# Routing shares of a mixture of experts read over 128 partitions, and sixteen position-row transfers

### What is the reference?

```python
x = x + layernorm(attention0(layernorm(x)))      # 4 x 1024 x 256, 16 heads of 16, causal
x = x + layernorm(experts(layernorm(x)))         # 16 experts, 176 features, top 4 of each of 256 tokens
x = x + layernorm(attention1(layernorm(x)))      # causal, with position bias slope * (key - query)
x = x + layernorm(x @ binarized(weight).T + bias)

# experts, for the 256 tokens of the first rows; every other token gets 0 from it
h = silu(x @ gate[e].T) * (x @ up[e].T)          # for each chosen expert e
out[token] += (h @ down[e].T) * topk_weight[token, e]
```

### What does the change do?

The routing indices and weights are read over 16 partitions, one for each expert, ahead of the second half of x. VectorE makes the 16 x 256 shares in two operations after it has normalised the first half of x, and they are stored in DRAM. For each chunk a transfer (two where a chunk spans two experts: 36 in all) reads them back over the 128 feature partitions, and counts among the chunk's weights. The share matmuls, the turning and the copy of the shares and GpSimd's part are gone. The position rows go in 16 transfers instead of 32. Shares of chunks 0 to 5 are read during attention 0, those of 6 to 10 with the weights and ahead of the position rows, the rest with their weights.

```diff
+EARLY_SHARES, LATE_SHARES = 6, 16
...
+            share_dram=nc.dram_tensor("shares", [NE, MT_TILES * P], F32).ap(),
...
-        t["pos_k"] = sb("pos_k", [P, DC, PAIRS, S], BF16)
+        t["pos_k"] = sb("pos_k", [P, DC, S // C, PAIRS, C], BF16)
...
-        t["expert_owners"] = place(t["scratch"], PARTS * NE, [CHUNKS * P], BF16)
-        t["expert_shareT"] = place(t["scratch"], PARTS * NE, [tokens], BF16)
+        t["expert_shares"] = [place(t["scratch"], P, [tokens]) for _ in range(EARLY_SHARES)]
+        t["expert_shares"] += [t["kT"][:, 0].rearrange("p a s -> p (a s)")[:, n * tokens:(n + 1) * tokens] if n < 8 else
+                               t["kT"][:, 1].rearrange("p a s -> p (a s)")[:, (n - 8) * tokens:(n - 7) * tokens]
+                               for n in range(LATE_SHARES - EARLY_SHARES)]
         t["w_down"] = [place(t["scratch"], P, [D]) for _ in range(FIRST_IN_FLIGHT)]
+        room[0] = 0
+        t["chosen"], t["chosen_weights"], t["share"], t["expert_no"] = (place(probs, NE, shape) for shape in (
+            [TOPK * tokens], [TOPK * tokens], [tokens], [1]))
...
+                    for dst, name in ((t["chosen"].bitcast(I32), "topk_idx"), (t["chosen_weights"], "topk_weight")):
+                        sp.dma_start(dst, io[name].rearrange("(o p) s k -> o (p s k)", o=1).to_broadcast([NE, P * MT_TILES * TOPK]))\
+                            .then_inc(routing_loaded, 16)
+                    sp.dma_start(t["expert_no"], io["expert_no"][0:1].rearrange("o e -> e o")).then_inc(routing_loaded, 16)
             for dst, src in masks:
                 sp.dma_start(dst, src).then_inc(masks_loaded, 16)
             sp.wait_ge(transposed, 2)
             sp.dma_start(b_rows, io["b_rows"]).then_inc(biases_loaded, 16)
-            for dst, src in ((idx, "topk_idx"), (chosen, "topk_weight"), (expert_no, "expert_no")):
-                sp.dma_start(dst, io[src]).then_inc(routing_loaded, 16)
+            sp.wait_ge(share_made, 1)
+            sp.dma_start(t["share_dram"], t["share"]).then_inc(share_stored, 16)
...
-                    keys = io["pos_k"].rearrange("r (g u h t) -> r g h u t", g=NG, u=S // C, h=GH)[:, 2 * c + half]
-                    queries = io["pos_q"][2 * c + half]
-                    for a in range(PAIRS):
-                        sp.dma_start(t["pos_k"][at:at + POS_ROWS, c, a].rearrange("r (u t) -> r u t", u=S // C),
-                                     keys[:, 2 * a + head]).then_inc(pos_loaded, 16)
-                        sp.dma_start(t["pos_q"][at:at + POS_ROWS, c, a], queries[:, 2 * a + head]).then_inc(pos_loaded, 16)
+                    keys = io["pos_k"].rearrange("r (g n h t) -> r g h n t", g=NG, n=S // C * PAIRS, h=2)
+                    sp.dma_start(t["pos_k"][at:at + POS_ROWS, c].rearrange("r u a t -> r (u a) t"),
+                                 keys[:, 2 * c + half, head]).then_inc(pos_loaded, 16)
+                    queries = io["pos_q"][2 * c + half].rearrange("r (a h) t -> r h a t", h=2)
+                    sp.dma_start(t["pos_q"][at:at + POS_ROWS, c], queries[:, head]).then_inc(pos_loaded, 16)
...
+                if u == 0:
+                    make_share(dve)
...
+    def make_share(dve):
+
+        def link(ins):
+            dve.wait_ge(t["vector_linked"], linked(t, ins))
+
+        picked, by_token = t["chosen_weights"], t["chosen_weights"].rearrange("e (p s k) -> e s p k", s=MT_TILES, k=TOPK)
+        dve.wait_ge(routing_loaded, 16 * 3)
+        link(nc.vector.scalar_tensor_tensor(picked, t["chosen"].bitcast(I32), t["expert_no"], picked, ALU.is_equal, ALU.mult))
+        nc.vector.reduce_sum(t["share"].rearrange("e (s p) -> e s p", s=MT_TILES), by_token, axis=AX_X).then_inc(share_made, 1)
...
-            for step in (prepare_biases, prepare_shares, prepare_binary):
+            for step in (prepare_biases, prepare_binary):
...
+            act.wait_ge(t["share_stored"], 16)
...
+    def owners_of(f):
+
+        runs = []
+        for e in range(f * P // FI, (f * P + P - 1) // FI + 1):
+            runs.append((e, max(e * FI - f * P, 0), min((e + 1) * FI - f * P, P)))
+        return runs
+
+    share_slots = [f if f < LATE_SHARES else f - LATE_SHARES for f in range(chunks)]
+    arrived_by = [16 * sum(2 + len(owners_of(g)) for g in range(f % slots, f + 1, slots)) for f in range(chunks)]
+
+    def load_share(sp, f):
+
+        for e, first, end in owners_of(f):
+            sp.dma_start(t["expert_shares"][share_slots[f]][first:end], t["share_dram"][e:e + 1].to_broadcast([end - first, tokens]))\
+                .then_inc(weights_arrived[f % slots], 16)
...
-        sp.dma_start(owners[0:PARTS * NE, :], io["owners"]).then_inc(owners_loaded, 16)
+        sp.wait_ge(t["share_stored"], 16)
         for f in range(FIRST_IN_FLIGHT):
             load(sp, f)
+        for f in range(EARLY_SHARES):
+            load_share(sp, f)
...
+            if f >= EARLY_SHARES:
+                load_share(sp, f)
         t["position_rows"](sp)
         for f in range(slots, chunks):
             sp.wait_ge(in_made, f - slots + 1)
             sp.wait_ge(down_done, f - slots + 1)
             load(sp, f)
+            load_share(sp, f)
...
-        dve.wait_ge(share_turned, 1)
-        nc.vector.tensor_copy(shareT[0:PARTS * NE], shareT_bank[0:PARTS * NE, 0:tokens // 2].bitcast(BF16))\
-            .then_inc(shareT_done, 1)
...
-            dve.wait_ge(share_made, f + 1)
+            dve.wait_ge(weights_arrived[f % slots], arrived_by[f])
             if f >= 3:
                 dve.wait_ge(down_done, f - 2)
-            nc.vector.tensor_tensor(hiddenT[:, f % 3], hidden[:, f % 2], shares[:, f % 2], ALU.mult).then_inc(act_done, 1)
+            nc.vector.tensor_tensor(hiddenT[:, f % 3], hidden[:, f % 2], t["expert_shares"][share_slots[f]], ALU.mult).then_inc(act_done, 1)
...
-        for s in range(nt):
-            last = nc.tensor.transpose(shareT_bank[0:PARTS * NE, s * P // 2:(s + 1) * P // 2].bitcast(BF16),
-                                       t["share_parts"][:, s].rearrange("p a e -> p (a e)"), t["ident_b"][:])
-        last.then_inc(share_turned, 1)
...
-            pe.wait_ge(weights_arrived[f % slots], 32 * (f // slots + 1))
+            pe.wait_ge(weights_arrived[f % slots], arrived_by[f])
...
-            if f >= 2:
-                pe.wait_ge(act_done, f - 1)
-            if f == 1:
-                pe.wait_ge(out0.x_done, out0.tiles)
-            nc.tensor.matmul(shares[:, f % 2], owners[0:PARTS * NE, f * P:(f + 1) * P], shareT[0:PARTS * NE],
-                             start=True, stop=True).then_inc(share_made, 1)
```

More of the change, by code:

```diff
@@ L344, in sandwich @@
             ident=sb("ident", [P, P]),
-            ident_b=sb("ident_b", [P, P], BF16),
             ones_column=sb("ones_column", [P, 1]),
@@ L367, in sandwich @@
             den=sb("den", [P, chunks, NG * GH * C // P]),
-            share_parts=sb("share_parts", [P, MT_TILES, PARTS, NE], BF16),
             idle_zeros=sb("idle_zeros", [P, P + C], BF16),
@@ L546, in project_qkv @@
         x_arrived = [sem(n + f"x_arrived{u}") for u in range(2)]
[L547 to L550, removed]
+        (early_loaded, weights_loaded, biases_loaded, routing_loaded, share_made, share_stored, masks_loaded, late_loaded, pos_loaded,
+         ones_set, constants_set, select_made, pool_chain, sizes) = (sem(n + name) for name in (
+             "early_loaded", "weights_loaded", "biases_loaded", "routing_loaded", "share_made", "share_stored", "masks_loaded",
+             "late_loaded", "pos_loaded", "ones_set", "constants_set", "select_made", "pool_chain", "sizes"))
+        t["share_stored"] = share_stored
         room = norm[:, 1].rearrange("p s d -> p (s d)")
@@ L555, in project_qkv @@
         size = t["x_own"][:, DC:2 * DC, :]
[L556 to L559, removed]
+        alpha = room[:, 0:8]
         binary = t["x_own"][:, 0:DC, :]
-        t["prepared"] = (3 + sum(2 * part + 1 for part in range(PARTS)) + 1 + MT_TILES * TOPK + TOPK - 1
-                         + 2 * PARTS - 1 + 1 + 4 * DC)
+        t["prepared"] = 3 + sum(2 * part + 1 for part in range(PARTS)) + 1 + 4 * DC
         t.update(masks_loaded=masks_loaded, late_loaded=late_loaded, weights_loaded=weights_loaded, pool_chain=pool_chain,
@@ L569, in project_qkv @@
     weights = [(t["w_qkv"][:, 0], io["w_qkv"][:, 0])]
-    masks = [(t["b_v"][:], io["b_v"]), (t["ident_b"][:], io["ident_b"])]
+    masks = [(t["b_v"][:], io["b_v"])]
     for half in range(2):
@@ L797, in prepare_biases @@
             link(nc.gpsimd.tensor_copy(t["bias_rows"][row], b_rows[row]))
[L799 to L814, removed]
     def prepare_binary(pool):
@@ L924, in select @@
             if i == 0 and a == 0:
-                pe.wait_ge(t["pos_loaded"], 16 * 32)
+                pe.wait_ge(t["pos_loaded"], 16 * 2 * 2 * 2 * DC)
                 pe.wait_ge(t["sizes"], DC + 2)
-            positions = t["pos_k" if m >= 2 else "pos_q"]
+            token_part, _ = order[i]
```

(22 more changed lines are left out.)

### What did one profiled run look like?

One profiled execution on the slowest core, in us unless ns is written; L12 is line 12 of the kernel. 1 busy time (PEld: TensorE's weight loads), 2 busy tenths in 40 slices (PEclk: granted clock), 3 DMA queues, 4 the chain that ended last, 5 costly groups with the idle time before them and its releaser, 6 DMA issues.

```text
span 397.5 us, 6954 instructions; the slowest of 8 cores (393.7 to 397.5 us)
## 1 busy us (share of the span) xinstructions
PE 360.0 (91%) x2821; PEld 202.4 (51%) x2821; DVE 248.4 (62%) x440; ACT 165.5 (42%) x227; POOL 77.7 (20%) x150
## 2 busy tenths in 40 slices
PE   8599879999899899998999899999998799999984
PEld 3255544544334343445777676667663344544642
DVE  3455697889888986045235643344549888884374
ACT  1254402566565657963101022212340256679122
POOL 7368060042100104422310200000000000000074
PEclk9999995999999999999999999999999999999999
DMA  6360000000000702003262940000020000000001
GB/s 162 93 208 1 1 3 1 5 24 20 18 7 3 201 3 72 10 6 98 61 218 38 290 148 0 0 2 0 2 54 0 2 2 2 3 3 3 2 0 53
DMA packets 14909, 18.09 MB, mean 46 GB/s; under 512 B 4269, under 2 KB 10221, under 8 KB 14878
## 3 DMA queue, kind: packets, MB, share of 16 engines
q1 hardware_dynamic: 13214, 15.48, 13.5%
q0 software_dynamic: 1664, 2.17, 2.0%
HBM read 15.22 MB, written 0.66 MB: 40 GB/s over the span
## 4 chain that ended last, share of the span: by engine, by line
PE 62%; DVE 12%; ACT 8%; DMA 6%; SPq 5%; issue 4%; POOL 3%; POOLq 0%; ACTq 0%; DVEq 0%
PE psum L1109 12%; PE psum L1047 7%; DVE tops L1153 7%; PE psum L1096 7%; ACT prob L1130 7%; PE psum L1517 6%; PE psum L1073 6%; PE psum L902 5%; PE psum L919 5%; PE psum L946 4%; PE psum L1535 3%; DMA x<-in_x 3%; POOL rstd L501 2%; SPq L634 2%; PE psum L1315 2%
## 5 line engine op out<-in xcount | busy, mean ns | idle before, releaser
L1130 ACT ACTIVATE prob<-psum 128x1024 f32<-128x1024 f32 (+3 forms) x128 | 110.2, 893 | 89.2 <-PE psum L1096 88.1
L1153 DVE TENSOR_REDUCE tops<-psum 128x2 f32<-128x1024 f32 (+3 forms) x120 | 133.2, 1149 | 20.5 <-PE psum L1073 19.9
L1109 PE MATMUL psum<-prob,val 128*32 128x512 f32 (+7 forms) x640 | 61.6, 465 | 0.9 <-ACT prob L1130 0.9
L1073 PE MATMUL psum<-kT,qT 64*128 64x512 f32 (+3 forms) x288 | 57.2, 422 | 1.9 <-ACT prob L1130 1.6
L1096 PE MATMUL psum<-qT,kT 64*128 64x512 f32 (+7 forms) x320 | 56.4, 392 | 2.5 <-DVE tops L1153 1.5
L500 POOL TENSOR_SCALAR shifted<-moments 128x1 f32<-128x1 f32 (+2 forms) x23 | 5.0, 219 | 187.8 <-DVE moments L487 187.2
L1417 ACT ACTIVATE prob<-psum 128x256 f32<-128x256 f32 x22 | 8.4, 384 | 63.3 <-PE psum L1517 63.3
L1096 PEld LDWEIGHTS psum<-qT,kT 64*128 64x128 f32 x320 | 28.0, 189 | 12.3 <-DVE tops L1153 7.1
L1073 PEld LDWEIGHTS psum<-kT,qT 64*128 64x128 f32 x288 | 27.1, 194 | 13.5 <-ACT prob L1130 6.4
L1187 POOL DMA_DIRECT2D norm<-heads x32 | 15.9, 502 | 91.5 <-ACT heads L1139 91.4
L1047 PE MATMUL psum<-later_keys,eyes 64*128 64x256 bf16 (+2 forms) x288 | 27.5, 271 | 5.7 <-ACT prob L1130 2.6
(11 more groups left out here) (118 smaller groups left out, 411.5 us busy)
## 6 DMA issues: line engine op xcount, KB each, us to landing
prob<-in_w_in SPq DMA_DIRECT2D x14, 256.0 KB, 5.0
prob<-in_w_down SPq DMA_DIRECT2D x14, 128.0 KB, 5.7
w_qkv<-in_w_qkv SPq DMA_DIRECT2D x2, 768.0 KB, 8.6
w_qkv<-in_w_in SPq DMA_DIRECT2D x6, 256.0 KB, 4.8
x<-in_x SPq DMA_DIRECT2D x2, 512.0 KB, 7.3
norm<-heads POOLq DMA_DIRECT2D x32, 32.0 KB, 1.8
scratch<-in_w_down SPq DMA_DIRECT2D x8, 128.0 KB, 5.1
normT<-inverses POOLq DMA_DIRECT2D x4, 256.0 KB, 4.0
```

Of the source, the lines that this page charges most:

```text
L1073: last = nc.tensor.matmul(psum[:, slot_bank(s) + half, (a - a0) * keys:(a - a0 + 1) * keys], qT[halves[half], g, qc, a, j * P:(j + 1) * P] ...
L1109: last = nc.tensor.matmul(accs[h * VW:(h + 1) * VW, k % 2, q0 - qc * C:C], val[:, g, kb, h * VW:(h + 1) * VW], prob[:, v % PROBS, h // 2, ...
L1130: nc.scalar.activation(prob[:, v % PROBS, a0:a0 + per, :, 0:q1 - q0].rearrange("p a h q -> p h a q"), psum[:, slot_bank(s):slot_bank(s) + ...
L1153: nc.vector.reduce_max(tops[:, k, 0 if masked else 1, :, a0:a0 + per, j], psum[:, slot_bank(s):slot_bank(s) + 2, 0:per * keys] .rearrange( ...
```

### How fast was the old version?

| | us |
|---|---|
| median of 3 runs | 399.96 (398.41 to 402.38) |
| span of the profiled execution, slowest core | 397.5 (cores 393.7 to 397.5) |
| TensorE busy | 360.0 (91%) |
| VectorE busy | 248.4 (62%) |
| ScalarE busy | 165.5 (42%) |
| GpSimd busy | 77.7 (20%) |
| TensorE's share of the chain that ended last | 62% |
| TensorE busy in 180 to 276 us, at granted clock 1.00 | 91.74 of 96 |

### Did it help?

The kernel became slower: 405.51 us median of 20 runs (402.17 to 432.06) against 401.61 us of the kernel before (median of 20). The forecast was 395.7 us, in a range of 393 to 399.3.

What follows compares the result with a forecast made beforehand. TensorE was taken as the expert stage's limit, with weights late at chunks 6 and 11. Gains of 2.9 and 2.3 us sum to 5.2, against 0.9 lost at the start: 399.96 - 5.2 + 0.9 = 395.7 us, range 393 to 399.3.

Steps and rivals of the forecast that it cites:

- TensorE saves 0.21 us with each share matmul: Expert stage, TensorE the limit: each chunk's share matmul holds the chain 0.21 us; chunks 11 to 21 save 2.3 us.
- 7.8 less 3.9: SyncE's queue ahead of chunk 11: fewer position rows give back 7.8 us, eight share transfers of chunks 6 to 10 take 3.9.
- two share transfers cost chunk 6 only 0.9 us of issuing: Chunk 6 waits 0.9 us more for issuing, starts near 200.6 us as before; TensorE's saving up to there is lost.
- sixteen position rows fewer give back 7.8 us: SyncE's queue: 7.8 us given back; weights already there when TensorE is ready for chunk 11 near 218.5 us, 2.9 us gained.
- The price of 0.49 us for an old one: SyncE's queue before chunk 11: 32 position rows and one load, issued from 201.59 to 217.83 us, take 0.49 us each.
- 0.9 us is lost at the start: Start: three routing transfers ahead of x's second half and two VectorE operations mostly fit in 4.49 us idle; 0.9 us lost.
- The strongest way to a kernel that is not faster: Routing values land after x's second half, costing 4 us; share transfers keep chunks 6 and 11 late: 400.5 us.

### Why was the prediction wrong?

The experts' features are worked on in 22 chunks, each with its own weights and shares to load; the loads of chunks 6 to 10, the position rows and the loads of chunk 11 and on stand in this order in SyncE's queue.

The main cause: the shares' transfers put onto SyncE's queue made TensorE wait at chunk 6 (3.7 us, median of the cores) and at chunk 11 (4.3 us), where it had waited 0.0 and 0.4 us, and its clock fell to the lower level behind the waits. With the transfers of chunks 6 to 21 left out and all else in place the kernel took 395.93 us, 0.989 of the kernel before, where the change gave 1.010. The 2.1% between the two are these transfers.

- **That TensorE saves 0.21 us with each share matmul: right, and a little small.** With the late transfers left out, the stretch from chunk 11 to the last down product took 48.9 us instead of 51.8, a gain of 2.9, where 11 x 0.21 = 2.3 was forecast. That kernel's 395.9 us is the forecast of 395.7 to 0.2 us, and that is in part luck: the forecast moved chunk 11's loads 3.9 us forward as 7.8 less 3.9, and that kernel moved them 4.0 us forward as 4.0 less nothing, since it has no share transfers there (loads counted from chunk 6's first to chunk 11's first).

- **That two share transfers cost chunk 6 only 0.9 us of issuing, so that it starts as before: wrong, the step counted the issuing of the transfers and not their landing.** A share transfer of up to 128 KB took 6.4 us from issue to landing (median, slowest core), where 128 KB of weights took 5.5, and it stood last in the chunk's loads, on the semaphore for which TensorE waits. Chunk 6 started 3.4 us later than before by the median core, while its loads were issued only 0.5 us later (195.3 against 194.8). The time to landing depended on the source: with the same transfers reading a row of DRAM for each partition, instead of one row for all, it was 4.1 us, the weights beside them landed in 3.8 to 4.2 us (medians by kind) instead of 5.1 to 5.5, and the whole kernel took 1.0004 of the kernel before. That TensorE was held by the shares here was shown by giving them a semaphore of their own, for which only VectorE waits: the wait at chunk 6 fell from 3.7 to 1.5 us, though the kernel still took 1.0083 of the kernel before.

- **That sixteen position rows fewer give back 7.8 us, and chunk 11 finds its weights: wrong, the term was priced by the number of transfers.** The merged transfers cost more each: a pair took 1.4 us of SyncE's queue, against 0.93, and 16 took 12.1 us where 32 had taken 15.7. The price of 0.49 us for an old one was also that of the slowest core, with one that took 1.42 us in it; on the eight cores 32 of them took 13.0 to 15.7 us. From chunk 6's first load to chunk 11's the queue took 20.0 us before, 16.0 us with the merged rows and no late shares, and 21.8 us with both (medians over the cores): the merging gave back 4.0 us, not 7.8, and the eight share transfers added 5.8, not 3.9: single ones of them took up to 1.4 us to issue instead of 0.43, and single transfers of position rows behind them up to 1.9 instead of 0.52 to 0.57. Chunk 11's loads were so issued 2.3 us later than before (217.1 against 214.8), instead of 3.9 us earlier. With the position rows moved behind the loads of chunk 14, chunk 11's loads were issued at 204.1 us (median), the wait at chunk 11 was 0.0 us on every core, and the kernel took 400.29 us, 1.0009 of before.

- **The clock was not in the sum: TensorE's slower matmuls behind a wait were put at nothing.** On the slowest core the eight matmuls behind the wait at chunk 11 took 3.78 us instead of 1.89, at a mean granted clock of 0.67 from 228 to 236 us, so part of the time at 1.2 GHz instead of 2.4. From chunk 11 to the last down product the kernel after the change took 51.4 us, against 48.9 without the late share transfers and 49.1 with the position rows moved behind the loads of chunk 14, the two kernels without a wait there, and 51.8 in the kernel before: of the 2.9 us that this stretch could gain, about 2.4 were paid back to the clock. By the Trainium skill, "TensorE: Matmul & The Clock Gate", section "Part 1: The HAM clock gate", the slow clock is the array's default and activity releases it. The trace agrees: the eight matmuls right behind the wait were slow, and the next chunk's eight, from 233.72 us on, took 1.89 us again.

- **That 0.9 us is lost at the start: too small.** VectorE's two operations took 2.48 us (2.3 forecast), but the routing values came only at 12.29 us, so just 1.4 us of them fitted ahead of where the moments of the second half had started (13.67). Without routing transfers and without the two operations the experts began 2.3 us sooner than with them (179.9 against 182.2 us). Against the kernel before, the start was behind by 0.8 us at the second half's transposes, 2.3 us at attention 0's first scores and 1.5 us at chunk 0. It is a lesser part: with it gone and the transfers left in, the kernel still took 1.0072 of before.

- **The strongest way to a kernel that is not faster: near in kind, wrong in weight.** The forecast joined late routing values to late share transfers, at 400.5 us. The share transfers alone were enough (1.0072 of the kernel before with the making of the shares left out), and the forecast had no term for the DMA engines' time that one row read for many partitions costs, nor for the clock. Slower weights against the kernel before are no part of it: they landed in 4.8 to 5.7 us before and in 5.1 to 5.5 after (medians by kind, slowest cores).

By the Trainium skill, "Perfetto Trace Analysis", section "What 'DMA-bound' means", a kernel can be bound on the sequencer that issues transfers, whose track is then solid DMA slices. The trace agrees for the stretch ahead of chunk 11's loads: on the slowest core SyncE's queue had no gap of 0.1 us from 199.00 to 220.5 us, while the DMA engines moved at most 169 GB/s in any slice of 0.2 us from 213 to 220, and up to 374 in a slice of 0.4 us in the burst of loads behind it.

The costs are not simply added. A row of its own for each partition, or the position rows moved, brought back about 1% each, and the late transfers together 2.1%; both at once was not tried.

### What carries over to other kernels?

A value that TensorE computes in 0.2 us in passing is not free when it is read back by DMA: count its place in the issuing queue, its time to landing beside everything it runs with, and which engine's semaphore it joins. Read one DRAM row into many partitions only where nothing waits, or store a row for each partition first (the kernel that did this stored rows of other experts, so what it costs to store the right ones is not measured), and let only the engine that uses the values wait for them. Price a merged transfer from a trace of that shape, and put loads that an engine will wait for ahead of those that are needed later.

### What did the runs show of the hardware?

- Of 36 share transfers of up to 128 KB, with each reading one 1 KB row of DRAM for all its partitions, the median landed in 6.4 us (5.2 to 6.5 on the single cores); with 26 of them reading as many rows as partitions, in 4.1 us (3.9 to 4.2). In bursts around chunk 11, each 16 us long, the queue moved 2.85 MB at 78.7% busy with the former and 3.84 MB at 81.8% with the latter. Why is not shown; only the rows read were changed (with them the DRAM tensor, eight times as large, and seven small stores added at the start).
- Fewer, larger position-row transfers took SyncE longer to issue, each: 0.52 to 0.57 us (keys) and 0.78 (queries) instead of 0.36 to 0.42 (medians of a core), in every kernel of this study that had them in this form, with and without share transfers in flight.
- Of the sixteen waits for shares at chunks 6 and 11 on the eight cores of the kernel after, twelve were followed by eight matmuls in 2.6 to 3.8 us, partly or wholly at the lower clock, and four by the 1.99 us of the full clock. Behind the waits for weights of the kernel before (0.2 to 2.0 us) it was 1.99 us each time.
